# Layer-1 scores and maxima as 32-row tiles of TensorE, with the maxima added by VectorE

**Profile.** The page is one execution under the profiler, slowest core; times in us unless marked ns, Lnnn a source line. Parts: engine busy times, 40 slices in busy tenths (PEclk is TensorE's granted clock), DMA queues, the critical chain, the costliest instruction groups (busy, mean ns, idle before and its releaser), DMA issues.

```text
span 666.6 us, 8363 instructions; the slowest of 8 cores (659.7 to 666.6 us)
## 1 busy us (share of the span) xinstructions
PE 585.3 (88%) x2924; PEld 368.7 (55%) x2924; DVE 433.1 (65%) x772; ACT 350.9 (53%) x503; POOL 262.4 (39%) x205
## 2 busy tenths in 40 slices
PE   7799799878998798987898978879899997989996
PEld 6444345434554344553445544435576775878885
DVE  4656785777676874777766676587564349655555
ACT  3567466245654364543354356546555654555562
POOL 2144454433534452424541021221433444456664
PEclk9999799897997898987999899989999999899999
DMA  4333633132210111110000000000000000000000
GB/s 115 82 68 84 182 101 81 47 95 80 80 33 14 33 34 36 33 32 1 0 1 1 0 1 1 0 1 1 1 0 1 1 1 0 1 18 0 2 0 17
DMA packets 16147, 21.35 MB, mean 32 GB/s; under 512 B 2369, under 2 KB 9826, under 8 KB 16098
## 3 DMA queue, kind: packets, MB, share of 16 engines
q1 hardware_dynamic: 16098, 20.74, 12.0%
HBM read 11.79 MB, written 0.55 MB: 19 GB/s over the span
## 4 chain that ended last, share of the span: by engine, by line
PE 58%; DVE 22%; ACT 9%; issue 6%; DMA 3%; SPq 1%; POOL 0%; POOLq 0%; ACTq 0%; DVEq 0%
PE ring L1350 34%; PE O L1350 12%; PE Y L1350 8%; DVE nrm L1065 4%; DVE nm L1095 4%; DVE nm L1222 3%; ACT qk L861 3%; DMA xin<-x 2%; DVE qk L1083 2%; PE Y L1448 2%; ACT qk L866 2%; DVE qk L1088 1%; DVE st L1051 1%; PE Y L1402 1%; DVE th L1298 1%
## 5 line engine op out<-in xcount | busy, mean ns | idle before, releaser
L1350 PE MATMUL ring<-qk 128*128 128x512 f32 (+1 forms) x640 | 194.9, 429 | 26.2 <-ACT qk L930 9.1
L1350 PEld LDWEIGHTS ring<-qk 128*128 128x128 f32 (+1 forms) x640 | 111.9, 194 | 107.8 <-issue 59.5
L807 POOL TENSOR_TENSOR hs<-hs,th 128x512 f32<-128x512 f32 x64 | 92.6, 1446 | 108.2 <-DVE th L1298 108.1
L1350 PE MATMUL O<-Pt,V 128*64 128x512 f32 (+1 forms) x512 | 110.8, 642 | 4.3 <-ACT hs L887 2.5
L877 ACT ACTIVATE Pt<-ring 128x1024 f32<-128x1024 f32 x64 | 65.6, 1025 | 61.4 <-PE ring L1350 60.9
L1222 DVE TENSOR_REDUCE nm<-ring 128x2 f32<-128x1024 f32 x64 | 76.7, 1220 | 32.5 <-PE ring L1350 32.0
L1298 DVE SCALAR_TENSOR_TENSOR th<-th,ring 128x512 f32<-128x512 f32 x64 | 43.9, 687 | 78.7 <-ACT th L971 78.6
L1095 DVE TENSOR_REDUCE nm<-ring 128x2 f32<-128x1024 f32 x64 | 75.1, 1215 | 29.1 <-PE ring L1350 29.1
L766 POOL TENSOR_TENSOR PS<-PS,Pt 128x1024 f32<-128x1024 f32 x32 | 76.2, 2382 | 44.5 <-ACT Pt L877 43.0
L940 ACT ACTIVATE Pt<-ring 128x1024 f32<-128x1024 f32 x64 | 65.4, 1025 | 44.5 <-PE ring L1350 44.4
L968 ACT ACTIVATE hs<-ring 128x512 f32<-128x512 f32 x64 | 38.3, 599 | 73.1 <-PE ring L1350 73.1
(11 more groups left out here) (185 smaller groups left out, 723.0 us busy)
## 6 DMA issues: line engine op xcount, KB each, us to landing
qk<-qk SPq DMA_DIRECT2D x64, 128.0 KB, 2.3
wgu<-wgu SPq DMA_DIRECT2D x8, 512.0 KB, 4.5
wd<-wd SPq DMA_DIRECT2D x8, 256.0 KB, 4.8
biasd<-tabx SPq DMA_DIRECT2D x1, 2048.0 KB, 12.0
xin<-x SPq DMA_DIRECT2D x4, 256.0 KB, 4.0
Pt<-wqkv SPq DMA_DIRECT2D x1, 768.0 KB, 7.6
Pt<-wmod SPq DMA_DIRECT2D x2, 256.0 KB, 5.3
out<-acc SPq DMA_DIRECT2D x4, 128.0 KB, 1.8
```

Source lines behind the costliest of these rows:

```text
L807: pool.tensor_tensor(hs[:, turn(ph, n), :], hs[:, turn(ph, n), :], th[:, n % 2, :], ALU.mult).then_inc(hs_up.sem, 1)
L1350: return pe.matmul(o, lhsT, rhs, start=start, stop=stop, **k)
```

**Timings so far.**

| what | value |
|---|---|
| median of 3 runs | 673.64 us |
| the profiled execution's own time | 668.37 us |
| its span, first to last instruction, slowest core | 666.6 us |
| spans of the 8 cores | 659.7 to 666.6 us |
| TensorE matmul busy | 585.3 us (88%) |
| VectorE busy | 433.1 us (65%) |
| ScalarE busy | 350.9 us (53%) |
| GpSimd busy | 262.4 us (39%) |
| granted TensorE clock, mean per core | 0.948 to 0.953 |

**Computes.**

```python
# layer 1, x is (16, 512, 128)
h = _layernorm(x) * (1 + ca) + sa
q = (h @ Wq.T).reshape(B, S, 16, 8).transpose(0, 2, 1, 3)
k = (h @ Wk.T).reshape(B, S, 16, 8).transpose(0, 2, 1, 3)
v = (h @ Wv.T).reshape(B, S, 16, 8).transpose(0, 2, 1, 3)
attn = softmax(einsum('bhsd,bhtd->bhst', q, k) * 128 ** -0.5) + rel_bias
x = x + ga * layernorm(einsum('bhst,bhtd->bhsd', attn, v))   # with gamma, beta
# then a softmax-weighted sum over 8 experts: down(silu(gate(h)) * up(h))
```

**Change tried.**

- The stationary weights of the projection are laid out so that each head of a group has 32 contraction rows of its own: three copies of its 8 dimensions, and 8 zero columns. A projection now writes 128 rows instead of 96.
- ScalarE and VectorE write the high and low parts with a scale and a bias per partition, so that the three products are over the same rows; the last 8 rows of a head are ones on the key's side. Both VectorE instructions cover 128 partitions instead of 32.
- The masks, GpSimd's masked copies of the keys and the buffer `ks` are gone; ScalarE and TensorE do not wait for them any more.
- `max1` and `sc1` contract over 32 rows (before: 96 and 128), two heads in one unit from two different row tiles. The maxima's pair of heads is the one that the scores beside it do not use.
- The maxima are written to a 128-column tile (zeroed once), turned as four full 128x128 tiles, and added to the 128 query rows by VectorE. Before, ScalarE copied 4 rows. In VectorE's order this addition stands after the steps that end the group.
- `ws` is now a view of `w0`.

```diff
-        w1 = sb("w1", [P, 2, 2, G, 3, QR], F32R)
+        w1 = sb("w1", [P, 2, 2, H1, 4, DH1], F32R)
-        nm1 = sb("nm1", [P, 2, NC, HG])
+        nm1 = sb("nm1", [P, NC, P])
...
-            for qd in range(3):
-                for lo in (True, False):
-                    mk = mask[QR * qd:QR * qd + QR, :]
-                    pool.affine_select(out=mk, in_=mk, compare_op=ALU.is_ge, fill=0.0,
...
-            def proj1(ph, g):                                   # GpSimd
-                pool.wait_ge(lo1_up.sem, lo1_up.at(ph.path, t, 2 * g + 1))
-                for h in range(HG):
-                    pool.tensor_scalar(K1[g % 2][0:96, h, :], as32(ks[:, :]), mask[:, h:h + 1], 1.0,
-                                       ALU.mult, ALU.mult).then_inc(km_up.sem, 1)
...
             def proj1(ph, g):                                   # ScalarE
-                act.activation(X1[g % 2][0:96, :], u[0:96, 0, :], COPY).then_inc(hi1_up.sem, 1)
-                act.wait_ge(km_up.sem, km_up.at(ph.path, t, HG * g - 1))
-                act.activation(ks[:, :], u[0:96, 1, :], COPY).then_inc(hi1_up.sem, 1)
-
-            def mt1(ph, g):
-                act.wait_ge(mt1_ps.sem, mt1_ps.at(ph.path, ph.k, g))
-                act.activation(X1[g % 2][96:100, :], unit(ph, "mt1", g)[0:4, 0, :], COPY).then_inc(m1_up.sem, 1)
+                act.activation(X1[g % 2], u[:, 0, :], ID, scale=signq[:, 0:1]).then_inc(hi1_up.sem, 1)
+                act.activation(K1[g % 2], u[:, 1, :], ID, bias=onerow[:, 0:1], scale=signk[:, 0:1]
+                               ).then_inc(hi1_up.sem, 1)
...
             def proj1(ph, g):                                   # VectorE
-                dve.tensor_tensor(X1[g % 2][32:64, :], u[32:64, 0, :], as32(X1[g % 2][32:64, :]), ALU.subtract
-                                  ).then_inc(lo1_up.sem, 1)
+                dve.scalar_tensor_tensor(X1[g % 2], u[:, 0, :], slot[:, 1:2], as32(X1[g % 2]), ALU.mult, ALU.add
+                                         ).then_inc(lo1_up.sem, 1)
...
-                dve.tensor_reduce(nm1[:, g % 2, 2 * half:2 * half + 2, h], unit(ph, "max1", g, k)[:, :, :], X,
+                row = 2 * QR * hp + 3 * DH1
+                dve.tensor_reduce(nm1[:, c, row:row + QR + 1:QR], unit(ph, "max1", g, k)[:, :, :], X,
                                   ALU.max, negate=True).then_inc(max1_up.sem, 1)
+
+            def mt1(ph, g):
+                dve.wait_ge(mt1_ps.sem, mt1_ps.at(ph.path, ph.k, g))
+                dve.tensor_tensor(X1[g % 2], unit(ph, "mt1", g)[:, 0, :], as32(X1[g % 2]), ALU.add
+                                  ).then_inc(m1_up.sem, 1)
...
             def max1(ph, g, k):                                 # TensorE
-                h, half = k // 2, k % 2
-                for j in range(2):
-                    c = 2 * half + j
-                    i = mm(u[:, j, :], X1[b][0:96, c * P:(c + 1) * P], K1[b][0:96, h, :])
+                c, hp = k // 2, 1 - k % 2
+                pe.wait_ge(lo1_up.sem, lo1_up.at(ph.path, t, 2 * g + 1))
+                for i2 in range(2):
+                    r = rows1(2 * hp + i2)
+                    i = mm(u[:, i2, :], X1[b][r, c * P:(c + 1) * P], K1[b][r, :])
                 i.then_inc(max1_ps.sem, 1)
 
             def mt1(ph, g):
-                    i = pe.transpose(u[0:4, 0, c * P:(c + 1) * P], nm1[:, g % 2, c, :], ident[:, :])
+                    i = pe.transpose(u[:, 0, c * P:(c + 1) * P], nm1[:, c, :], ident[:, :])
 
             def sc1(ph, g, jc, hp):
                 for i2 in range(2):
-                    i = mm(u[:, i2, :], K1[b][:, 2 * hp + i2, jc * P:(jc + 1) * P], X1[b][:, :])
+                    r = rows1(2 * hp + i2)
+                    i = mm(u[:, i2, :], K1[b][r, jc * P:(jc + 1) * P], X1[b][r, :])
```

More of the change, by code:

```diff
@@ L34 @@
 X = mybir.AxisListType.X
+XY = mybir.AxisListType.XY
 CORES = 8
@@ L340, in build_program @@
         rev = sb("rev", [P, E0])
-        mask = sb("mask", [96, HG])
+        slot = sb("slot", [P, 4])
+        onerow = sb("onerow", [P, 1])
+        signq = sb("signq", [P, 1])
+        signk = sb("signk", [P, 1])
         neghalf = sb("neghalf", [P, NC])
@@ L375, in build_program @@
         oh = sb("oh", [P, NC, E0])
-        ks = sb("ks", [96, S], F32R)
         rz1 = sb("rz1", [P, NC, HG])
@@ L383, in build_program @@
         acc = sb("acc", [P, NC, D])
-        ws = sb("ws", [P, 2, 2, 2, FF // 2], F32R)
         V1 = V[:, :, :].rearrange("p c (h m) -> p c h m", h=H1)
         X1 = [qk[:, i, 0, 0, :] for i in range(2)]
-        K1 = [qk[:, i, 2:4, :, :].rearrange("p a b n -> p (a b) n") for i in range(2)]
+        K1 = [qk[:, i, 2, 0, :] for i in range(2)]
         OT = [oT[:, 0:2, :].rearrange("p a n -> p (a n)")[:, 0:S + 2 * P],
@@ L406, in build_program @@
         fTs = [fT, hT]
+        ws = (w0[:, :, :].rearrange("p a n -> p (a n)")[:, 0:4 * FF]
+              .rearrange("p (q a k n) -> p q a k n", q=2, a=2, k=2))
         stage = Pt[:, :, :, :].rearrange("p a b n -> p (a b n)")
@@ L446, in build_program @@
         s_init = sem("vector_init")
+        s_slots = sem("slot_columns")
         gates_ps = signal("gates_ps", 1, 1)
@@ L486, in build_program @@
         hi1_up = signal("hi1_up", 2 * G, 0)
-        m1_up = signal("m1_up", G, 0)
         p1_up = signal("p1_up", 2 * NC * G, 0)
@@ L510, in build_program @@
         max1_up = signal("max1_up", 8 * G, 0)
+        m1_up = signal("m1_up", G, 0)
         att_up = signal("att_up", G, 0)
@@ L532, in build_program @@
         vt_up = signal("vt_up", 1, 0)
-        km_up = signal("km_up", HG * G, 0)
         g1_up = signal("g1_up", 1, 0)
@@ L710, in _ @@
             pool.memset(upper[:, :], 1.0).then_inc(s_gconst, 1)
-            pool.memset(mask[:, :], 1.0).then_inc(s_gconst, 1)
-            pool.wait_ge(s_gconst, 3)
+            pool.wait_ge(s_gconst, 2)
             pool.affine_select(out=ident[:, :], in_=ident[:, :], compare_op=ALU.not_equal, fill=1.0,
@@ L717, in _ @@
                                base=0, pattern=[[1, P]], channel_multiplier=-1).then_inc(s_gconst, 1)
-            for qd in range(3):
-                for lo in (True, False):
-                    mk = mask[QR * qd:QR * qd + QR, :]
-                    pool.affine_select(out=mk, in_=mk, compare_op=ALU.is_ge, fill=0.0,
-                                       base=0 if lo else DH1 - 1, pattern=[[-DH1 if lo else DH1, HG]],
-                                       channel_multiplier=1 if lo else -1).then_inc(s_gconst, 1)
-                    pool.wait_ge(s_gconst, 6 + 2 * qd + (not lo))
             pool.memset(neghalf[:, :], -0.5).then_inc(s_gconst, 1)
@@ L729, in _ @@
             pool.memset(cs[:, 0, :], 0.0).then_inc(s_gconst, 1)
+            pool.memset(nm1[:, :, :], 0.0).then_inc(s_gconst, 1)
             pool.memset(rawt, 0.0).then_inc(s_tab, 1)
@@ L792, in tv_step @@
                                    ).then_inc(xb_up.sem, 1)
-            def proj1(ph, g):
-                t = ph.k
-                pool.wait_ge(lo1_up.sem, lo1_up.at(ph.path, t, 2 * g + 1))
-                for h in range(HG):
-                    pool.tensor_scalar(K1[g % 2][0:96, h, :], as32(ks[:, :]), mask[:, h:h + 1], 1.0,
-                                       ALU.mult, ALU.mult).then_inc(km_up.sem, 1)
             def post1(ph):
@@ L808, in gu @@
                                    ).then_inc(hs_up.sem, 1)
-            pool.wait_ge(s_gconst, 21)
+            pool.wait_ge(s_gconst, 15)
             run(pool, {"scb": scb_step, "xp": xp, "ln": ln,
                     "sum0": sum0, "v1": v1,
-                       "tv": tv_step, "proj1": proj1, "post1": post1, "gu": gu},
+                       "tv": tv_step, "post1": post1, "gu": gu},
                 [pool_a])
@@ L823, in init @@
                 if n == 0:
-                    act.wait_ge(s_gconst, 4)
+                    act.wait_ge(s_gconst, 3)
                     for i in range(2):
@@ L831, in init @@
                         act.activation(w0[:, 0, q], raw0[:, q], COPY).then_inc(s_whi, 1)
[L832 to L835, removed]
             def ht(ph, l):
@@ L923, in proj1 @@
                 u = unit(ph, "proj1", g)
-                act.activation(X1[g % 2][0:96, :], u[0:96, 0, :], COPY).then_inc(hi1_up.sem, 1)
-                act.wait_ge(km_up.sem, km_up.at(ph.path, t, HG * g - 1))
-                act.activation(ks[:, :], u[0:96, 1, :], COPY).then_inc(hi1_up.sem, 1)
-            def mt1(ph, g):
-                act.wait_ge(mt1_ps.sem, mt1_ps.at(ph.path, ph.k, g))
-                act.activation(X1[g % 2][96:100, :], unit(ph, "mt1", g)[0:4, 0, :], COPY).then_inc(m1_up.sem, 1)
+                if ph.first and g == 0:
+                    act.wait_ge(s_slots, 4)
+                act.activation(X1[g % 2], u[:, 0, :], ID, scale=signq[:, 0:1]).then_inc(hi1_up.sem, 1)
+                act.activation(K1[g % 2], u[:, 1, :], ID, bias=onerow[:, 0:1], scale=signk[:, 0:1]
+                               ).then_inc(hi1_up.sem, 1)
             def sc1(ph, g, jc, hp):
```

(63 more changed lines are left out.)

**Predicted.** TensorE was taken to bound layer 1. Savings of 18.7 us over eight groups, less 2.4 us for the turns and 1.5 us for VectorE's other steps, gave about 15 us net: 659 us, range 644 to 670.

**After the run.** Run time went up by 2.8%.

The changed kernel takes 686.15 us, the median of 10 runs (681.68 to 699.6), against 674.01 us before, also the median of 10 (662.29 to 689.08). The ratio is 1.0284, 95% interval 1.0207 to 1.036: slower by 2.8%, about 19 us. In some executions of either kernel the cores of one die are granted a lower clock than the others; the medians hold such executions, the ratios here leave out those that this lengthened clearly.

A forecast was written before the change was run, and what follows sets the result against it.

The forecast's parts named there:

- TensorE bounds layer 1: Layer 1: TensorE is the limit, busy 13.21 of 15 us without the mixture and 18.86 of 20 us with it.
- A matmul of 512 columns costs 0.24 us before, from 34 in a row on the chain in 8.19 us: Layer 1's 256 score and maxima matmuls: each was taken to cost 0.24 us before the change.
- A row-tiled matmul costs 0.15 us, since each needs its weight load: Layer 1's scores and maxima after the change: 0.15 us each, as row tiles may overlap but loads take 0.13 us each.
- 2.9 us of TensorE saved per group: Layer 1's groups of heads: 256 x 0.09 = 23 us of TensorE time saved, 2.9 us per group.
- 2 us saved in each of the five groups without the mixture: Layer 1's five groups without the mixture: 2 us each reaches the end, as maxima reductions of 9.8 us become the floor.
- The full 2.9 us in each of the three groups with the mixture: Layer 1's three groups with the mixture: all of the 2.9 us saved per group reaches the end.
- The turn costs back 0.3 us each, and 1.5 us in all for VectorE's other steps: Turns of the maxima: 0.1 us for VectorE's addition, 0.2 us for full transposes, 2.4 us in all, plus 1.5 us waiting.
- GpSimd's masks were off the path: GpSimd's masks in the kernel before: taken to be off the path, with no saving counted for them.
- the sum itself: Layer 1: 18.7 us saved in eight groups, less 2.4 and 1.5 us at the turns, about 15 us net.
- The rival that was named: Layer 1: row tiles do not overlap, the addition waits; nothing saved, 8 x 0.7 us added, 679 us; slower given 0.07.

**Why the prediction was wrong.**

659 us (644 to 670) were forecast, 15 us less than before. The kernel took 686.15 us, 12 us more by the medians, and 2.8% (about 19 us) by the ratio. The main cause of the loss is TensorE's clock. From 320 to 500 us, layer 1 and for the most part before the mixture joins in, the granted clock fell from 0.96-1.00 to 0.75-0.85. The loss lies between the first and the last turn of the maxima (a turn is the four transposes that open a group of heads; there are eight): 178.4 us before and 190.4 us after as the mean of the eight cores. In the same execution of the changed kernel, the one group that shares its time with no other step took 16.9 us on a core at the full clock and 20.1 us on cores at half clock for 10.2 us of it, 0.31 us for each us at half; before the change it took 18.7 us. A core was at half clock for 9 us of this part before and for 70 us after, on average; 61 us at 0.31 are about 19 us. That is an estimate; by it the clock turned some 7 us of gain into 12 us of loss. An experiment agrees: with 64 needless full-height matmuls put into the waits of the changed kernel, and no wait removed, the clock rose to 0.88-0.94 and this part fell from 190.4 to 178.6 us.

Two things lowered the clock, both shown.

- The height of the matmuls. With maxima and scores over all 128 rows, in series, the clock from 320 to 500 us was 0.92 to 0.94 on the four cores that no other slowing touched. With the same matmuls in series over 32 rows it was 0.60 to 0.66 on the six such cores, though TensorE was busy for longer, and the kernel took 757.84 us.
- The idle gap at each turn, in which TensorE waits for VectorE to add the maxima. With the addition put ahead of VectorE's two projection steps the gap shrank from 2.49 to 0.88 us, the clock rose from 0.75-0.85 to 0.83-0.89, and the time fell to 671.62 us. With no wait for the addition at all the clock was 0.86-0.92 and the time 665.62 us.

Much of the expected gain went into the long turn. Taking for each of the seven intervals between turns the fastest core, that part is 174.6 us in the kernel before, 175.5 us as the change has it, 167.2 us with the addition first and 162.6 us with no wait for it. The clocks of these cores differ, full in every interval before and 0.75 to 1.00 in the others, so the differences hold some clock as well.

Point by point:

- "TensorE bounds layer 1": held. It is why a lower clock reached the end at all.
- "A matmul of 512 columns costs 0.24 us before, from 34 in a row on the chain in 8.19 us": misread. Only 4 of those 34 are scores or maxima; 24 are layer 0's gate step, 8 of them of 8 columns and 16 of 128, and 6 are a projection's. Two rows of them in the timeline of before:

```profile
375.60 0.95 PE L1350 MATMUL ring<-wg,h 128*128 128x8 f32 x8
...
379.90 2.91 PE L1350 MATMUL ring<-hT,w 128*96 128x512 f32 x6
```

- "A row-tiled matmul costs 0.15 us, since each needs its weight load": about right, and the overlap of a pair is complete. Pairs mostly start 3 to 4 ns apart, and a pair with its end takes 0.50 us, not 0.70. In the plain group at the full clock the 32 maxima and scores kept TensorE busy for 5.6 + 5.4 us before and 5.2 us after, 0.34 and 0.16 us each (by shape; records, busy us, mean ns; core 0 from 404.3 to 423.0 us before, then core 1 from 413.9 to 430.6 us after):

```profile
L1350 PE MATMUL ring<-qk 128*128 128x512 f32 x16 | 5.6, 433 | 1.7 <-ACT qk L930 1.3 <-DVE nm L1222 0.4
L1350 PE MATMUL ring<-qk 96*128 96x512 f32 x16 | 5.4, 416 | 0.2 <-ACT Pt L940 0.2
```

```profile
L1329 PE MATMUL ring<-qk 32*128 32x512 f32 x32 | 5.2, 487 | 4.2 <-DVE qk L1201 2.5 <-DVE nm L1195 1.1 <-ACT Pt L901 0.7
```

- "2.9 us of TensorE saved per group": too small. In the plain group its busy time fell from 16.83 to 12.51 us, by 4.3; the misread 0.24 made the saving smaller.
- "2 us saved in each of the five groups without the mixture": about right where a core was at the full clock throughout: the plain interval took 16.9 us where it had taken 18.7, even with the long turn, and 15.3 us with the addition first; the first interval took 20.7 where it had taken 22.3. In the other three of these groups the fastest cores took 0.6 to 1.8 us longer than before. VectorE's layer norm, gates and softmax stand in those intervals too, but the fastest cores were at clocks of 0.75 to 0.96 there, so the runs do not show which of the two took the gain.
- "The full 2.9 us in each of the three groups with the mixture": missed. The last interval between turns took 35.2 us before and 34.6 us after on its fastest core, both at the full clock, and from the last turn to the end nothing changed (156.4 and 156.5 us, means of the cores). The last group has scores but no maxima beside them, so half of the matmuls that were counted were not there.
- "The turn costs back 0.3 us each, and 1.5 us in all for VectorE's other steps", 3.9 us: mis-sized. TensorE's wait at the turns went from 8.5-9.2 us in all to 15.6-16.8 us, core by core, about 7 us more, because the addition stood behind two projection steps of 0.75 and 0.67 us, which themselves waited for ScalarE. The full transposes cost next to nothing: four took about 0.6 us before and after.
- "GpSimd's masks were off the path": the trace of before supports it. TensorE waited 0.4 us in all for them.

The step that failed is the sum itself: it took TensorE's durations at the full clock for the kernel after, with no term for the clock. The term was worth about 19 us by the estimate above; the turn (3 us too little) and the three groups with the mixture (8.7 us counted, 0.6 found in the last interval and none behind it) account for much of the rest. Before, the clock was 0.96 or more in this part, and nothing in the rows read said that it would stay there when the matmuls became lower and the gaps longer. The rival that was named, tiles without overlap and a late addition, came to 679 us; its late addition came true, its missing overlap did not, and the clock stood in its place.

Open: how the clock's cost divides between height and gap. The two act on each other, and no run here has low tiles with neither gap nor overlap changed; the one that tried it, with 32-row maxima in the kernel before (681.54 us, clock 0.92 to 0.95 on seven cores), made those matmuls start 0.1 us later after the one ahead as well.

**What to carry to other kernels.**

When a change makes the matmuls smaller or packs them, read the granted clock by stretch before and after, not the busy share: with 32-row matmuls in series TensorE was busy 167 of 180 us and still ran at 0.60. Give the clock a term of its own in the sum, and ask what the same work costs at half clock (1.94 us for 1.06). Before a row of the chain is divided by its count, look in the timeline at what the count holds: here only 4 of 34 matmuls were of the kind that was priced. When a step moves from one engine to another, look at what already stands ahead of it in the new engine's order: one swap of the addition and two projection steps in VectorE's order brought the changed kernel from a ratio of 1.028 to 1.006.

**What the runs showed of the hardware.**

- 512-column matmuls of 32 rows, in series and in one row tile, at the full clock start about as close as 128-row ones (0.23 to 0.34 us), but with 256 of them in layer 1 the clock granted from 320 to 500 us was 0.60 to 0.66, against 0.92 to 0.94 with 128 rows.
- Needless full-height matmuls in an idle gap of 2.5 us made the changed kernel faster: from the first to the last turn 190.4 became 178.6 us, clock from 0.75-0.85 to 0.88-0.94.
- In the kernel before, with 32-row maxima between 128-row scores, each 32-row matmul started 0.32 to 0.34 us after the one ahead; with 96 rows most started after 0.23 us. Why was not tried.
- The column tiles of P times V are hit by the clock nearly in full: eight records take 1.06 us at the high level and 1.94 us at the low one, 1.8 times as long.
- In three of the profiled executions some cores were granted 0.81, a level beside full and half, for about 100 to 155 us; this came in both layers, in layer 0 too, which no edit touched.
